# The last feed-forward's gate and up projection: f32 centred rows and f32 weights instead of three bf16 parts, with the inverse root applied behind the products

### Which function is being tuned?

```python
def _layernorm(x, axis=-1, eps=1e-05):
    m = jnp.mean(x, axis=axis, keepdims=True)
    v = jnp.var(x, axis=axis, keepdims=True)
    return (x - m) / jnp.sqrt(v + eps)

def _L1_ffn_ref(x, w_gate_up, w_proj):        # x (32, 64, 256) f32, w_gate_up (2048, 256), w_proj (256, 1024)
    def ternary_quant(w_fp32, g=64):
        w = w_fp32.astype(jnp.bfloat16)
        w_g = w.reshape(-1, g)
        scale = jnp.clip(jnp.mean(jnp.abs(w_g), axis=-1, keepdims=True), 1e-08, None)
        q = jnp.clip(jnp.round(w_g / scale), -1, 1)
        w_hat = (q * scale).reshape(w.shape)
        return w + jax.lax.stop_gradient(w_hat - w)
    def rms_norm(x): ...
    gu = jnp.einsum('bsd,hd->bsh', x, ternary_quant(w_gate_up))
    gate, up = jnp.split(gu, 2, axis=-1)
    h = jax.nn.silu(gate) * up
    hn = rms_norm(h)
    return jnp.einsum('bsh,dh->bsd', hn, ternary_quant(w_proj))

...
    x = x + _L1_ffn_ref(_layernorm(x, axis=-1), L1_ffn_w_gate_up, L1_ffn_w_proj)
```

### Which lines change?

x less its mean is turned, copied from PSUM as one f32 tile, and multiplied with the gate and up weights, now kept in f32: 4 matmuls of 512 columns for each piece instead of 12. The inverse root is a per-row factor, so it is applied behind the products: as the scale of the Silu, and as a second factor in the gate's multiplication. One root chain serves both tiles, issued when both have been centred. The matmuls of a piece now go through the gate half first and the up half after it; the orders of the copies, of the gates, of the projection's halves and of the two last VectorE steps change as the diff shows.

```diff
--- before.py
+++ after.py
@@ -1420,10 +1420,9 @@
     G = H1 // 4
 
     N2 = FF // 2
-    h_norm = [layernorm_buffers(k, f"ln3{t}", tiles=[t]) for t in range(NT)]
-    h_xn = k.sb("h_xn", [P, NT, KB, P])
-    rest = k.sb("h_rest", [P, NT, KB, P])
-    parts = k.sb("h_parts", [P, PARTS, NT, KB, P], BF16)
+    h_norm = layernorm_buffers(k, "ln3")
+    h_xc = k.sb("h_xc", [P, NT, KB, P])
+    h_xT = k.sb("h_xT", [P, NT, KB, P])
     sil = k.sb("h_sil", [P, 2, N2])
     h = k.sb("h_h", [P, NT, 2, HB // 2, P])
     hT = k.sb("h_hT", [P, NT, HB, P])
@@ -1437,9 +1436,9 @@
     ps_h = [(flat(ps_q[0][:]), flat(ps_q[1][:])), (flat(ps_q[2][:]), ps_s01[0][:])]
     ps_t = [bank.rearrange("p (b n) -> p b n", n=P) for bank in (ps_p0[:], ps_o0[:])]
     ps_out = [flat(ps_hx[:, 0]), ps_s01[1][:, 0:D]]
-    (h_normed, x_turned, high_ready, rest_ready, mid_ready, parts_ready, multiplied, sil_ready, h_ready, h_turned, hT_ready,
+    (h_centred, x_turned, xT_ready, multiplied, sil_ready, h_ready, h_turned, hT_ready,
      h_projected, stats_made, out_ready, stored) = k.sems(
-        "f2", "normed x_turned high_ready rest_ready mid_ready parts_ready multiplied sil_ready h_ready h_turned hT_ready "
+        "f2", "centred x_turned xT_ready multiplied sil_ready h_ready h_turned hT_ready "
               "projected stats_made out_ready stored")
     with nc.Block() as block:
         @block.scalar
@@ -1477,30 +1476,24 @@
             move_out(3)
 
 
-            def norm(t):
-                act.wait_ge(h_norm[t]["ready"], 1)
-                act.activation(flat(h_xn[:, t]), k.x[:, t, :], ACT.Identity, bias=k.shift[:, t:t + 1], scale=k.rstd[:, t:t + 1]).then_inc(h_normed, 1)
-
-            def cut(t):
+            def move_x(t):
                 act.wait_ge(x_turned, t + 1)
-                act.activation(parts[:, 0, t], ps_hx[:, t], ACT.Copy).then_inc(high_ready, 1)
-                act.wait_ge(rest_ready, t + 1)
-                act.activation(parts[:, 1, t], rest[:, t], ACT.Copy).then_inc(mid_ready, 1)
+                act.activation(h_xT[:, t], ps_hx[:, t], ACT.Copy).then_inc(xT_ready, 1)
 
             def silu(n):
+                t, j = divmod(n, 2)
                 act.wait_ge(multiplied, n + 1)
+                if n == 0:
+                    act.wait_ge(h_norm["ready"], 1)
                 need(act, h_ready, n - 1)
-                act.activation(sil[:, n % 2], ps_h[n % 2][0], ACT.Silu).then_inc(sil_ready, 1)
-
-            norm(0)
+                act.activation(sil[:, j], ps_h[j][0], ACT.Silu, scale=k.rstd[:, t:t + 1]).then_inc(sil_ready, 1)
+
+            move_x(0)
             move_groups(k, act, 5, ps_g4[1])
-            cut(0)
 
             act.activation(k.unused[:], k.ones[:, 0:1], ACT.Silu)
-            silu(0)
-            norm(1)
-            cut(1)
-            for n in range(1, 2 * NT):
+            move_x(1)
+            for n in range(2 * NT):
                 silu(n)
 
         @block.vector
@@ -1546,24 +1539,17 @@
                 vec.wait_ge(projected, t + 1)
                 link(vec.tensor_tensor(k.x[:, t, :], ps_y[t], k.x[:, t, :], ALU.add))
 
-            def rest_of(t):
-                vec.wait_ge(high_ready, t + 1)
-                vec.tensor_tensor(rest[:, t], ps_hx[:, t], parts[:, 0, t], ALU.subtract).then_inc(rest_ready, 1)
-
-            def low(t):
-                vec.wait_ge(mid_ready, t + 1)
-                vec.tensor_tensor(parts[:, 2, t], rest[:, t], parts[:, 1, t], ALU.subtract).then_inc(parts_ready, 1)
-
-            add(0)
-            layernorm_measure(k, vec, h_norm[0], 0)
-            layernorm_mean(k, vec, h_norm[0])
-            layernorm_scale(k, vec, h_norm[0])
-            rest_of(0)
-            low(0)
-            add(1)
-            layernorm_measure(k, vec, h_norm[1], 1)
-            layernorm_mean(k, vec, h_norm[1])
-            layernorm_scale(k, vec, h_norm[1])
+            def centre(t):
+                layernorm_measure(k, vec, h_norm, t)
+                vec.wait_ge(k.vec_steps, k.vec_count)
+                link(vec.bn_aggr(h_norm["mv"][:, t, :], h_norm["stats"][:, t, :]))
+                vec.tensor_scalar(flat(h_xc[:, t]), k.x[:, t, :], h_norm["mv"][:, t, 0:1], None, ALU.subtract).then_inc(h_centred, 1)
+
+            for t in range(NT):
+                add(t)
+                centre(t)
+            layernorm_scale(k, vec, h_norm, shift=False)
+            vec.sem_inc(h_norm["ready"], 1)
 
             def move_h(n):
                 t, j = divmod(n, 2)
@@ -1573,7 +1559,7 @@
             def gate(n):
                 t, j = divmod(n, 2)
                 vec.wait_ge(sil_ready, n + 1)
-                vec.tensor_tensor(flat(h[:, t, j]), ps_h[j][1], sil[:, j], ALU.mult).then_inc(h_ready, 1)
+                vec.scalar_tensor_tensor(flat(h[:, t, j]), ps_h[j][1], k.rstd[:, t:t + 1], sil[:, j], ALU.mult, ALU.mult).then_inc(h_ready, 1)
 
             def measure(n):
                 t, j = divmod(n, 2)
@@ -1596,10 +1582,8 @@
 
             gate(0)
             measure(0)
-            rest_of(1)
-            low(1)
+            gate(1)
             move_h(0)
-            gate(1)
             measure(1)
             gate(2)
             move_h(1)
@@ -1609,8 +1593,8 @@
             move_h(2)
             measure(3)
             move_h(3)
+            root_mean_square(1)
             add_out(0)
-            root_mean_square(1)
             add_out(1)
 
         @block.gpsimd
@@ -1680,23 +1664,22 @@
 
 
             def turn_x(t):
-                pe.wait_ge(h_normed, t + 1)
+                pe.wait_ge(h_centred, t + 1)
                 for b in range(KB):
-                    last = pe.transpose(ps_hx[:, t, b, :], h_xn[:, t, b, :], k.ident[:])
+                    last = pe.transpose(ps_hx[:, t, b, :], h_xc[:, t, b, :], k.ident[:])
                 last.then_inc(x_turned, 1)
 
-            def gate_up(n, of=range(PARTS)):
+            def gate_up(n):
                 t, j = divmod(n, 2)
                 need(pe, h_ready, n - 1)
-                for i in range(of[0] * KB, (of[-1] + 1) * KB):
-                    part, b = divmod(i, KB)
-                    if b == 0:
-                        pe.wait_ge((high_ready, mid_ready, parts_ready)[part], t + 1)
-                    for a in range(2):
-                        last = pe.matmul(ps_h[j][a], parts[:, part, t, b, :], k.wguT[:, b, a * FF + j * N2:a * FF + (j + 1) * N2],
-                                         start=(i == 0), stop=(i == PARTS * KB - 1))
-                if of[-1] == PARTS - 1:
-                    last.then_inc(multiplied, 1)
+                pe.wait_ge(xT_ready, t + 1)
+                for a in range(2):
+                    if n == 0 and a == 1:
+                        pe.wait_ge(k.g_moved, NR)
+                    for b in range(KB):
+                        last = pe.matmul(ps_h[j][a], h_xT[:, t, b, :], k.wguT[:, b, a * FF + j * N2:a * FF + (j + 1) * N2],
+                                         start=(b == 0), stop=(b == KB - 1))
+                last.then_inc(multiplied, 1)
 
             def turn_h(n):
                 t, j = divmod(n, 2)
@@ -1706,12 +1689,12 @@
                     last = pe.transpose(ps_t[j][:, b, :], h[:, t, j, b, :], k.ident[:])
                 last.then_inc(h_turned, 1)
 
-            def project_h(t):
-                for b in range(HB):
-                    if b % (HB // 2) == 0:
-                        pe.wait_ge(hT_ready, 2 * t + b // (HB // 2) + 1)
+            def project_h(t, j):
+                pe.wait_ge(hT_ready, 2 * t + j + 1)
+                for b in range(j * (HB // 2), (j + 1) * (HB // 2)):
                     last = pe.matmul(ps_out[t], hT[:, t, b, :], k.wpT[:, b, :], start=(b == 0), stop=(b == HB - 1))
-                last.then_inc(h_projected, 1)
+                if j == 1:
+                    last.then_inc(h_projected, 1)
 
             for b in range(BO):
                 score(b)
@@ -1734,17 +1717,18 @@
             turn_x(0)
             project(1, of=range(HP // 2, HP))
             gate_up(0)
-            gate_up(1, of=range(2))
             turn_x(1)
-            gate_up(1, of=range(2, PARTS))
+            gate_up(1)
             turn_h(0)
-            for n in range(2, 2 * NT):
-                gate_up(n)
-                turn_h(n - 1)
-            pe.wait_ge(k.g_moved, NR)
-            project_h(0)
-            turn_h(2 * NT - 1)
-            project_h(1)
+            gate_up(2)
+            turn_h(1)
+            gate_up(3)
+            turn_h(2)
+            project_h(0, 0)
+            project_h(0, 1)
+            turn_h(3)
+            project_h(1, 0)
+            project_h(1, 1)
 
         @block.sync
         def _(sp):
@@ -1779,7 +1763,7 @@
     k.ps_o = k.scopes[-2].enter_context(k.nc.psum_tensor("ps_o", [P, N0 * HD0], F32))
     l0_attention(k)
     k.close()
-    k.wguT = k.sb_later("wguT", [P, KB, 2 * FF], BF16, scope=k.folding)
+    k.wguT = k.sb_later("wguT", [P, KB, 2 * FF], scope=k.folding)
```

### Where does the old version spend its time?

One profiled execution on the slowest core, in us unless ns is written; L12 is line 12 of the kernel. 1 busy time (PEld: TensorE's weight loads), 2 busy tenths in 40 slices (PEclk: granted clock), 3 DMA queues, 4 the chain that ended last, 5 costly groups with the idle time before them and its releaser, 6 DMA issues. The chain is left out here.

```text
span 283.9 us, 4770 instructions; the slowest of 8 cores (279.9 to 283.9 us)
## 1 busy us (share of the span) xinstructions
PE 203.7 (72%) x1809; PEld 135.4 (48%) x1809; DVE 230.6 (81%) x478; ACT 160.0 (56%) x186; POOL 141.9 (50%) x91
## 2 busy tenths in 40 slices
PE   0859989155776686659756698555237799899995
PEld 0646854041444363435434567211135589766474
DVE  0569698758989989998899989999998875956885
ACT  1022959546988988898789945244540343446310
POOL 4000000301366876988955769995891195591000
PEclk9999999958869977997798889955555999999999
DMA  4999700944899995699970003000000000000001
GB/s 118 97 173 368 224 1 20 242 200 94 275 253 262 318 298 230 239 209 202 287 247 9 2 2 112 0 0 2 1 0 0 2 0 2 2 0 2 1 0 37
DMA packets 12982, 32.18 MB, mean 113 GB/s; under 512 B 1792, under 2 KB 8000, under 8 KB 10816
## 3 DMA queue, kind: packets, MB, share of 16 engines
q1 hardware_dynamic: 10624, 30.32, 36.4%
q0 software_dynamic: 2336, 1.57, 4.5%
HBM read 33.07 MB, written 0.39 MB: 118 GB/s over the span
## 5 line engine op out<-in xcount | busy, mean ns | idle before, releaser
L1063 POOL TENSOR_SCALAR probsT<-words 128x2048 bf16<-128x2048 uint8 x31 | 58.6, 1898 | 29.5 <-DVE words L903 14.3
L1018 ACT ACTIVATE probs<-scores,exp_bias 128x2048 uint8<-128x2048 f32 x32 | 64.0, 2000 | 6.0 <-DVE exp_bias L994 5.8
L929 PE MATMUL ps_s<-kT,qT 128*128 128x512 bf16 x128 | 45.4, 444 | 4.0 <-DVE top_scores L988 2.9
L988 DVE CUSTOM_DVE_ANT_0 scores<-ps_s,kstep_wide,top_scores 128x1024 f32<-128x1024 f32 x32 | 43.0, 1344 | 6.3 <-PE ps_s L929 3.4
L988 DVE CUSTOM_DVE_ANT_0 scores<-ps_s,kstep_wide,q_step 128x1024 f32<-128x1024 f32 x32 | 40.9, 1279 | 2.3 <-DMA kstep_wide<-kstep_rows_dram 1.3
L939 PE MATMUL ps_w<-ident,probs 128*128 128x128 bf16 x244 | 22.9, 248 | 25.8 <-ACT probs L1018 19.0
L939 PEld LDWEIGHTS ps_w<-ident,probs 128*128 128x128 bf16 x244 | 18.6, 113 | 39.7 <-ACT probs L1018 23.3
L343 PE MATMUL ps_k<-w_qkv,condT 128*128 128x256 f32 x64 | 17.8, 440 | 10.0 <-DMA condT<-in_condT 9.8
L905 ACT ACTIVATE words<-ps_w 128x1024 uint16<-128x1024 uint16 x20 | 20.4, 1018 | 7.3 <-PE ps_w L939 7.3
L953 PEld LDWEIGHTS ps_o<-v_int,probsT 128*128 128x128 bf16 x512 | 18.4, 100 | 10.8 <-issue 4.1
L343 PEld LDWEIGHTS ps_k<-w_qkv,condT 128*128 128x128 f32 x64 | 14.1, 224 | 13.3 <-issue 9.3
(11 more groups left out here) (272 smaller groups left out, 470.4 us busy)
## 6 DMA issues: line engine op xcount, KB each, us to landing
kstep_wide<-kstep_rows_dram SPq DMA_DIRECT2D x16, 1024.0 KB, 8.1
condT<-in_condT SPq DMA_DIRECT2D x4, 512.0 KB, 12.9
w_o<-in_W_oH SPq DMA_DIRECT2D x4, 512.0 KB, 8.5
w<-in_L_ffn_w1T SPq DMA_DIRECT2D x1, 1024.0 KB, 12.2
w<-in_L_ffn_w2T SPq DMA_DIRECT2D x1, 1024.0 KB, 13.6
w<-in_L_ffn_w3T SPq DMA_DIRECT2D x1, 1024.0 KB, 16.4
g_w<-in_L_ffn_w_gate_up POOLq DMA_DIRECT2D x1, 1024.0 KB, 24.7
uqT<-in_W_uqT SPq DMA_DIRECT2D x1, 768.0 KB, 8.6
```

What stands on the lines that cost most here:

```text
L929: last = pe.matmul(ps_s[m % SLOTS][:, j * 512:(j + 1) * 512], k.qT[:, t, h, :], k.kT[:, h // HEADS, cols], start=True, stop=True)
L988: vec.tensor_tensor_reduce(rows[:, n % NEGS, half], ps_s[m % SLOTS][:], k.kstep[:, h % STEPS, half], k.q_step[:, t, h:h + 1], -3e38 if c = ...
L1018: act.activation(probs[:, n % BUFS, :], rows[:, n % NEGS, :], ACT.Exp, bias=bias[:, n % BUFS:n % BUFS + 1], accum_out=k.expsum[:, n:n + 1] ...
L1063: pool.tensor_scalar(probsT[:, n % BUFS], flat(words[:, n % WORD_BUFS]).bitcast(U8).rearrange("p (b n r) -> p b r n", r=2, n=P), 1.0, 0.0, ...
```

### How long did it take before?

| | before |
|---|---|
| time, median of 3 runs | 287.32 us (285.72 to 288.75) |
| the profiled execution: time, span of its slowest core | 285.71 us, 283.9 us |
| TensorE (PE), weight loads (PEld) | 203.7 us (72%), 135.4 us (48%) |
| VectorE (DVE) | 230.6 us (81%) |
| ScalarE (ACT), GpSimd (POOL) | 160.0 us (56%), 141.9 us (50%) |
| granted TensorE clock from 234 us to the end | 1.00 |
| busy from 266.0 to 273.4 us: PE, DVE, ACT | 7.40, 5.68, 2.08 us |
| busy from 278.0 to 284.0 us: PE, DVE, ACT | 2.96, 3.36, 0.00 us |

### What did the forecast say?

VectorE was taken to set the end, so TensorE's 3.6 us gain would not show; VectorE's path summed to +0.1 us, with perhaps 0.2 more for the store. Predicted 287.4 us, range 285.5 to 289.2.

### Did it help?

The kernel now needs 1.0% more time.

| | before | after |
|---|---|---|
| device time, median of 20 runs each | 287.35 us (283.82 to 297.08) | 289.27 us (287.03 to 295.91) |
| ratio, 95% interval | | 1.0103, 1.007 to 1.0135 |
| span of the profiled execution, slowest core | 283.9 us | 286.4 us |
| first attention add to end of the last add | 26.9 us on all 8 cores | 29.7 us on all 8 cores |

The kernel became slower by 1%. The ratio leaves out the executions, found with every kernel here, in which the cores of one half of the chip run at a lower granted clock and which the medians and ranges include. The spans of single executions scatter by some us in the stages ahead. The stretch from VectorE's first attention add (the add of the attention's output to x for the first tile) to the end of its last add does not: it took 26.88 to 26.91 us on the eight cores before and 29.71 to 29.73 us after.

The account below looks back on a forecast made before the run.

Parts of the forecast that it names:

- the price of a matmul: Gate and up products: an f32 matmul of 512 columns costs 0.43 us, so four take about 1.8 us.
- a forecast gain of 0.9 us a piece: Gate and up products on TensorE: four f32 matmuls save 0.9 us for each of four column halves, 3.6 in all.
- VectorE sets the end: Last feed-forward: VectorE bounds its end, so TensorE's 3.6 us gain should not reach it.
- the prediction gave VectorE 5.2 us: First gate's end (267.55) to root mean square (272.75): VectorE needs 2 us less, as subtractions and waits for matmuls fall away.
- The roots did come late: One 3.3 us root chain behind the second tile's add: roots at 266.15, first Silu at 266.2 instead of 263.92.
- the first gate ended at 267.5: Feed-forward on VectorE: the first gate ends at 267.55 us, against 265.72 before.
- The gate's extra factor: Gate's multiplication on VectorE: the added factor should be free, as a scalar-tensor-tensor of 512 columns took 0.69 us.
- The two last adds in another order: Behind the last gate: the same VectorE work follows, only in another order.
- The first tile's store: End of the kernel: it moves from 278.65 to 281.3, right ahead of the last store, perhaps 0.2 us more.
- The prediction's sum: Whole VectorE path of the last feed-forward: +0.1 us, before perhaps 0.2 more for the store.
- no change: Device time stays within 1% of before, chance 0.82; predicted 287.4 us.
- the prediction's own way to slower: TensorE idles 2 us from 265.6, clock halves, later work adds some 4 us: 291.3 us; slower by over 1%: 0.09.

### Why was the prediction wrong: a trace record of an f32 matmul was counted as a whole matmul?

**The cause of the outcome.** The f32 products cost more TensorE time than the three bf16 parts, and TensorE set the pace. Four f32 matmuls of 512 columns take 3.44 us, the twelve bf16 ones that they replace took 2.59. Over four pieces that is +3.4 us. The kernel before with f32 products in place of the parts, and its order and root chains kept, went from 26.9 to 29.85 us between VectorE's first attention add and the end of its last add (the stretch); the whole change went to 29.7. Seen from the other side, the stretch of the changed kernel with twelve bf16 matmuls for each piece was 27.6 us.

**The step that failed: the price of a matmul.** The prediction read an f32 row of count 2 and 1.02 us as two matmuls of 0.43 us, and got 1.8 us for four. The code behind the row issues one matmul. In the trace after, four matmuls leave eight records:

```profile
260.58 3.60 PE L1680 MATMUL ps_aq<-wguT,h_xT 128*128 128x512 f32 x8
```

An f32 matmul of 512 columns is 0.86 us, four times the 0.216 us of a bf16 one (2.59 us for twelve). The Trainium skill, page FP8 and Floating Point Precision, section TensorE Precision Notes, says that true FP32 takes four passes through the array. The trace agrees in time, and shows two records, each as long as two bf16 matmuls. So the time of four bf16 matmuls stood against that of three, and a forecast gain of 0.9 us a piece was a loss of 0.85. The profile before could have shown it: the projection of a tile is 8 matmuls in the code, and its row had a count of 16.

```profile
273.45 3.62 PE L1713 MATMUL ps_ax<-wpT,h_hT 128*128 128x256 f32 x16
```

**"VectorE sets the end" was wrong for most of the feed-forward.** The prediction let the time of the products reach nothing, since VectorE would set the end of the feed-forward. TensorE was busy for 7.40 of 7.40 us from 266.0 to 273.4 in the profile before, and its idle time from 261.1 to the last turn of h at 276.9 was about 0.2 us. Only the 4.8 us from that turn on were VectorE's. From the end of the first gate to the first root mean square the prediction gave VectorE 5.2 us (6.9 before, so 1.7 less by its own times, which it rounded to 2), on the ground that the subtractions and its waits for matmuls fall away. It took 7.2 us, and 2.7 of them were waits for the second and third Silu, which themselves stood behind TensorE. TensorE had no idle time from 264.0 to 279.3:

```profile
264.00:279.30 15.30, 15.30 (x55) 8.94 (x54) 10.90 (x30) 3.13 (x5) 0.00 (x0) 1.00 0.00 1
```

(The columns are the length, then busy time of PE, PEld, DVE, ACT and POOL, then the granted clock and the DMA share.) The sum from the two traces: the last turn of h started 22.06 us behind the first attention add before and 24.87 after, +2.81. The products gave +3.4, and about 0.6 came back. Some 0.4 of that is a gap of TensorE before, where the second tile's normalised rows were late. By the starts it is larger than the 0.21 us of the row: a bf16 matmul follows the last one after 0.216 us, and the turn came after 0.59.

```profile
265.23 0.38 PE L1696 MATMUL ps_as<-wguT,h_parts 128*128 128x512 bf16 x1
265.82 0.44 PE L1685 MATMUL ps_ax<-ident,h_xn 128*128 128x128 f32 x2 [0.21 <-ACT h_xn L1482]
```

The longer products alone cover this gap: the kernel before with only the products changed, which still normalises its rows, has none there, and its stretch grew by 2.95 us and not by 3.4. What is left, 0.14 us between that kernel and the whole change, stands ahead of the first product, which started 6.14 us behind the first add instead of 6.27. From the last turn on both kernels took 4.8 us.

**What was right, and what only looks right.** The roots did come late, behind the second tile's add, and the first gate ended at 267.5 in the time of the trace before, against 267.55 in the prediction. Small misses cancel in that: the roots came some 0.3 us earlier than forecast, and the Silu and the gate took 0.69 and 0.75 us instead of 0.60 and 0.69. The gate's extra factor was forecast to be free, from a scalar-tensor-tensor whose factor is a fixed number. The same profile had one with a column as its factor, like the new gate, at 747 ns:

```profile
L1237 DVE SCALAR_TENSOR_TENSOR f_h<-ps_fh,f_level,f_sil 128x512 f32<-128x512 f32 x4 | 2.8, 747 | 0.1
```

The two last adds in another order changed nothing: with them put back, the stretch stayed at 29.7 us. The first tile's store, now right ahead of the last one, was given perhaps 0.2 us; the cores' spans ended 2.13 to 2.36 us behind the last add before and 2.20 to 2.28 us after, so no such cost shows.

**What the late root cost: nothing here, but it would have.** With each tile's root made right behind its own centring the stretch stayed at 29.7 us. With eight bf16 matmuls in place of the four f32 ones, the price that the prediction used, the same late root mattered. The prediction's sum was +0.1 us there, and the run showed 27.9 to 28.2 us, +1.0 to +1.3. TensorE idled for 2.67 us behind the late root, and its granted clock then fell to 0.59 over 3.75 us. With the early roots as well it idled for 0.86 us, the clock stayed at 1.00, and the stretch was 24.7 us, 2.2 less than before. So even at the assumed price the forecast of "no change" needed the clock to hold, and the prediction's own way to slower, a clock at half behind that idle time, was real, though it was worth 1.6 us by the longer batch and not 4.

**What stays open.** With twelve bf16 matmuls a piece the changed kernel's stretch was still 0.7 us longer than before. By the starts in its trace, TensorE lost 1.2 us there waiting for the first gate behind the late root, and it won back the 0.4 and 0.14 of above, which leaves about that much. It is also why bf16 products saved the changed kernel 2.1 us and not 3.4. That kernel with an early root was not run, so this is read from the traces and not shown by a run.

### What carries over to other kernels?

Compare a row's count with the number of calls in the code before its mean becomes a price. Here an f32 matmul leaves two records (an f32 transpose leaves one) and costs as much as four bf16 ones, so on TensorE a three-part bf16 split of one operand, with the other kept in bf16, beats it: 0.65 us against 0.86 for 512 columns. Before an engine is called the limit of a stage, look at every engine's idle time in that stage: one that is busy for all of it turns each added microsecond into time, whatever the chain of another engine looks like. Work that is moved off a path for being "only needed later" (the root) is harmless only as long as the engine behind it has something else to do.

### What did the runs show of the hardware?

- TensorE's clock fell behind a short gap. After 2.67 us without work, behind dense work at a granted clock of 1.00, the clock showed 0.59 over the next 3.75 us, and eight bf16 matmuls of 512 columns showed 3.44 us instead of 1.89. On the eight cores these matmuls showed 2.89 to 3.58 us. Behind gaps of 0.86 us (the same kernel with the roots made early) and 1.01 us (twelve bf16 matmuls a piece) the clock kept 1.00. The Trainium skill, page TensorE: Matmul & The Clock Gate, section "What's actually happening", describes the two levels (1.2 and 2.4 GHz) and that activity releases the lower one. The trace agrees: with TensorE at work the clock was 0.95 over the next 3.5 us and 1.00 behind them. Doing less work on TensorE thus made the stretch longer: 27.9 to 28.2 us with eight matmuls a piece, 27.6 with twelve.
- A factor that is a column of SBUF was not free: the Silu of 512 columns took 687 ns with it and 598 without, and the gate as scalar-tensor-tensor took 750 ns where the plain product took 686. In this change TensorE was busy all the while, so the longer Silu and gate did not set the time.
